# A short convolution's taps moved from VectorE to ScalarE and an accumulating transfer

## The diff under test

ScalarE makes two taps of each block, one straight into the block's place and one into a new tile `tap`. GpSimd issues a transfer that adds `tap` to the block. VectorE then adds the middle tap in place. GpSimd's list has the six `add_tap` in between the `sums`. The spectra are kept in three slots instead of four, read with overlapping slots, with the halves of `yf` swapped in exchange, and GpSimd's copies into the fourth slot are gone. TensorE's four `turn_vx` stand together ahead of `inverse(3)`.

```diff
-    def gpsimd(pool):
-        for k in range(KT):
-            pool.wait_ge(v, VALUES + k + 1)
-            pool.tensor_copy(ks[:, k, :, 3, :], ks[:, k, :, 0, :]).then_inc(twice, 1)
...
-    ks = ph.sb("ks", [P, KT, 2, 4, D])
+    ks = ph.sb("ks", [P, KT, 2, 3, D])
...
-    acc = ph.sb("acc", [P, SEQ])
+    acc, tap = ph.sb("acc", [P, SEQ]), ph.sb("tap", [P, SEQ])
...
-    STEPS = [2, 3, 2, 3, 2, 2]
+    STEPS = [1, 2, 1, 2, 1, 1]
...
+    def channels(n, par):
+        _, kind, h = ORDER[n]
+        return {"x1": vx[:, h, :], "v": acc[:, :], "x0": x0[par][:, h, :]}[kind]
...
+        def add_tap(n):
+            def stage(p, par):
+                i = 2 * p + par
+                wait(pool, tap_ticked, 6 * i + n)
+                pool.wait_ge(t0_done, 6 * i + n + 1)
+                pool.tensor_tensor(tap_tick[:, :], consts["eps"][:, 0:1], consts["eps"][:, 0:1], ALU.mult).then_inc(tap_ticked, 1)
+                pool.dma_start(channels(n, par), tap[:, :], accum_op=ALU.add).then_inc(tap_added, 16)
+            return stage
...
         def body(do):
             do(0, sums(0))
+            do(1, add_tap(0))
             do(-1, lambda p, par: back.factors(pool, consts, p, par))
+            do(1, add_tap(1))
+            do(0, sums(1))
             do(2, lambda p, par: front.factors(pool, consts, p, par))
-            do(0, sums(1))
+            do(1, add_tap(2))
             do(0, sums(2))
+            do(1, add_tap(3))
             do(0, sums(3))
+            do(1, add_tap(4))
+            do(1, add_tap(5))
             do(-1, add)
 
         front.factors(pool, consts, 0, 0)
+        add_tap(0)(0, 0)
+        add_tap(1)(0, 0)
         front.factors(pool, consts, 0, 1)
-        lf["gpsimd"](pool)
+        for n in range(2, len(ORDER)):
+            add_tap(n)(0, 0)
...
-                wait(act, cv, cv_at(i, n - 1) if n else CV * i)
-                act.activation(acc[:, :], u[:, 2:SEQ + 2], ACT.Identity, bias=sbias[:, m:m + 1],
-                               scale=sw[:, 2, m:m + 1]).then_inc(t0_done, 1)
+                if kind == "x1":
+                    wait(act, fold_done, 4 * i - 2 + 2 * h)
+                elif kind == "v":
+                    wait(act, cv, cv_at(i, 1) if h else cv_at(i - 1, 3))
+                else:
+                    wait(act, yv_done, 2 * (i - 1))
+                act.activation(channels(n, par), u[:, 2:SEQ + 2], ACT.Identity, bias=sbias[:, m:m + 1],
+                               scale=sw[:, 2, m:m + 1])
+                wait(act, tap_added, 16 * (6 * i + n))
+                act.activation(tap[:, :], u[:, 0:SEQ], ACT.Identity, scale=sw[:, 0, m:m + 1]).then_inc(t0_done, 1)
...
             do(1, keep_up(5))
+            do(1, keep_vt((0, 1)))
             do(1, first_tap(5))
-            do(1, keep_vt((0, 1)))
+            do(1, keep_vt((2, 3)))
             do(0, keep_anti)
-            do(1, keep_vt((2, 3)))
...
-                dve.wait_ge(t0_done, 6 * i + n + 1)
-                dve.scalar_tensor_tensor(acc[:, :], u[:, 1:SEQ + 1], sw[:, 1, m:m + 1], acc[:, :],
-                                         ALU.mult, ALU.add).then_inc(cv, 1)
-                dve.wait_ge(cv, base + 1)
-                dst = {"x1": vx[:, h, :], "v": acc[:, :], "x0": x0[par][:, h, :]}[kind]
-                dve.scalar_tensor_tensor(dst, u[:, 0:SEQ], sw[:, 0, m:m + 1], acc[:, :],
+                dve.wait_ge(tap_added, 16 * (6 * i + n + 1))
+                dst = channels(n, par)
+                dve.scalar_tensor_tensor(dst, u[:, 1:SEQ + 1], sw[:, 1, m:m + 1], dst,
                                          ALU.mult, ALU.add).then_inc(cv, 1)
...
-                        k_all = ks[:, k, part, :, :].rearrange("p (o s) d -> p o s d", o=2)
+                        two = ks[:, k, part, 0:2, :]
+                        k_all = bass.AP(tensor=two.tensor, offset=two.offset, ap=[two.ap[0], two.ap[1], *two.ap[1:]])
...
             do(1, turn_vx((0, 1)))
+            do(1, turn_vx((2, 3)))
             do(0, inverse(3))
-            do(1, turn_vx((2, 3)))
             do(2, turn(0))
```

More of the change, by code:

```diff
@@ L2119, in long_filter @@
     v = ph.sem("v")
-    twice = ph.sem("twice")
     LAYER = 8
@@ L2247, in vector @@
             for x, (bank, half, angle) in enumerate(HALF_TURNS):
-                last = dve.scalar_tensor_tensor(ks[:, k, bank, x // 2, :], pf[2 * (k % 2) + bank][:, half, :],
+                last = dve.scalar_tensor_tensor(ks[:, k, bank, (1, 2, 0)[x // 2], :], pf[2 * (k % 2) + bank][:, half, :],
                                                 hc[:, 3 if x // 2 == 1 else 0, k:k + 1], t1[k % 2][:, x, :],
@@ L2252, in vector @@
             yield
-    return {"sync": sync, "gpsimd": gpsimd, "scalar": scalar, "vector": vector, "tensor": tensor,
-            "done": v, "count": VALUES + KT, "twice": twice}
+    return {"sync": sync, "scalar": scalar, "vector": vector, "tensor": tensor, "done": v, "count": VALUES + KT}
 def hyena(nc, ctx, room, x_dram, y_dram, consts, grid_d, back_d, filter_args, in_w, in_b, sw_d, sb_d, out_w, outb_d):
@@ L2282, in hyena @@
     vT = ph.sb("vT", [P, KT, 2, D])
-    room.at += 2560
+    room.at += 2560 + 4096 - 32
     front = TokenNorm(ph, "front", 2 * TT)
-    tick = ph.sb("tick", [P, 1])
+    tick, tap_tick = ph.sb("tick", [P, 1]), ph.sb("tap_tick", [P, 1])
     spectra_at = room.at
@@ L2308, in hyena @@
     comb = [ph.sem(f"comb{n}") for n in range(2)]
-    ticked = ph.sem("ticked")
+    ticked, tap_ticked, tap_added = ph.sem("ticked"), ph.sem("tap_ticked"), ph.sem("tap_added")
     half = ph.sem("half")
@@ L2454, in stage @@
                 i = 2 * p + par
-                m, u = ORDER[n][0], up[n % 2]
+                m, kind, h = ORDER[n]
+                u = up[n % 2]
                 act.wait_ge(up_done, 12 * i + 2 * n + 2)
-                wait(act, cv, cv_at(i, n - 1) if n else CV * i)
-                act.activation(acc[:, :], u[:, 2:SEQ + 2], ACT.Identity, bias=sbias[:, m:m + 1],
-                               scale=sw[:, 2, m:m + 1]).then_inc(t0_done, 1)
+                if kind == "x1":
[8 more added lines that the diff above has]
+                act.activation(tap[:, :], u[:, 0:SEQ], ACT.Identity, scale=sw[:, 0, m:m + 1]).then_inc(t0_done, 1)
             return stage
@@ L2558, in stage @@
                     wait(dve, fold_done, 4 * i)
-                dve.wait_ge(t0_done, 6 * i + n + 1)
-                dve.scalar_tensor_tensor(acc[:, :], u[:, 1:SEQ + 1], sw[:, 1, m:m + 1], acc[:, :],
-                                         ALU.mult, ALU.add).then_inc(cv, 1)
-                dve.wait_ge(cv, base + 1)
-                dst = {"x1": vx[:, h, :], "v": acc[:, :], "x0": x0[par][:, h, :]}[kind]
-                dve.scalar_tensor_tensor(dst, u[:, 0:SEQ], sw[:, 0, m:m + 1], acc[:, :],
+                dve.wait_ge(tap_added, 16 * (6 * i + n + 1))
+                dst = channels(n, par)
+                dve.scalar_tensor_tensor(dst, u[:, 1:SEQ + 1], sw[:, 1, m:m + 1], dst,
                                          ALU.mult, ALU.add).then_inc(cv, 1)
                 if kind == "v":
-                    dve.wait_ge(cv, base + 2)
+                    dve.wait_ge(cv, base + 1)
                     dve.tensor_tensor(vx[:, h, :], acc[:, :], vx[:, h, :], ALU.mult).then_inc(cv, 1)
@@ L2676, in vector @@
         dve.wait_ge(rest_loaded, REST_COUNT)
-        dve.wait_ge(lf["twice"], KT)
+        dve.wait_ge(lf["done"], lf["count"])
         steps = Steps(dve, BATCH, AHEAD, BEHIND, body)
@@ L2760, in stage @@
                         for n in range(2):
-                            mm = pe.matmul(pG[h][:, r, folded(k, n), :], yf[k % 2][:, r, n, h * P:(h + 1) * P],
+                            mm = pe.matmul(pG[h][:, r, folded(k, n), :], yf[k % 2][:, 1 - r, n, h * P:(h + 1) * P],
                                            back_grid[:, n, k, :], start=k == 0 and n == 0,
```

## The computation

```python
up = jnp.einsum('bld,de->ble', u, in_w) + in_b
up = up.transpose(0, 2, 1)
uc = lax.conv_general_dilated(up, short_w[:, None, :], (1,), [(2, 2)], feature_group_count=INNER, ...)
uc = uc[..., :L] + short_b[None, :, None]          # three taps per channel
x0, x1, v = (uc[:, :D], uc[:, D:2 * D], uc[:, 2 * D:])
...                                                 # k: the long filter, made by a small network
vx = v * x1
y = jnp.fft.irfft(jnp.fft.rfft(vx, n=n) * jnp.fft.rfft(k, n=n), n=n)[..., :L]
v = y + vx * filt_bias[None, :, None]
yv = (v * x0).transpose(0, 2, 1)
return jnp.einsum('bld,de->ble', yv, out_w) + out_b
```

## Baseline

| what | value |
|---|---|
| time, median of 3 runs | 2866.85 us (2864.09 to 2867.59) |
| profiled execution, its own time | 2868.23 us |
| span of the profile | 2866.4 us |
| TensorE (PE) busy | 2735.1 us, 95% |
| VectorE (DVE) busy | 1717.1 us, 60% |
| ScalarE (ACT) busy | 1430.9 us, 50% |
| GpSimd (POOL) busy | 675.8 us, 24% |
| accumulating transfers of `hy_pm` | 64 of 512 KB, 4.9 us to land (median) |
| `hy_pm` transfers in the chain that ended last | 4% of the span |
| mean granted TensorE clock | 0.985 of full speed |

### One profiled run, no edit

The page is one execution under the profiler, slowest core; times in us unless marked ns, Lnnn a source line. Parts: engine busy times, 40 slices in busy tenths (PEclk is TensorE's granted clock), DMA queues, the critical chain, the costliest instruction groups (busy, mean ns, idle before and its releaser), DMA issues.

```text
span 2866.4 us, 43066 instructions
## 1 busy us (share of the span) xinstructions
PE 2735.1 (95%) x16100; PEld 2106.7 (73%) x16100; DVE 1717.1 (60%) x3382; ACT 1430.9 (50%) x2353; POOL 675.8 (24%) x677
## 2 busy tenths in 40 slices
PE   6999999779999999999999999999999999999997
PEld 2555555557777877878888877878787878788897
DVE  7889998667656676654434353535344444556665
ACT  4543444246554444346656555545555465545553
POOL 0344445347731121100202010111101010111122
PEclk9999999989999999999999999999999999999999
DMA  2346555636640111120101042413233134587631
GB/s 91 73 102 133 104 112 112 122 87 147 142 112 31 44 37 36 45 96 1 52 8 52 8 169 99 146 50 106 94 138 132 60 118 157 174 256 245 212 105 59
DMA packets 176442, 291.49 MB, mean 102 GB/s; under 512 B 13123, under 2 KB 137108, under 8 KB 167071
## 3 DMA queue, kind: packets, MB, share of 16 engines
q1 hardware_dynamic: 150302, 239.08, 25.3%
q0 software_dynamic: 25984, 50.34, 9.9%
HBM read 188.72 MB, written 67.11 MB: 89 GB/s over the span
## 4 chain that ended last, share of the span: by engine, by line
PE 77%; DMA 6%; DVE 5%; POOL 4%; issue 3%; ACT 3%; SPq 1%; POOLq 0%; DVEq 0%; ACTq 0%
PE t_pg L98 8%; PE t_pg L100 8%; PE t_pg L99 8%; PE t_pH L98 4%; PE t_pH L100 4%; PE t_pH L99 4%; PE t_pH L1254 4%; PE t_pH L1256 4%; PE t_pH L1255 4%; DMA hy_pm<-hy_pm 4%; PE la_pA L98 2%; POOL hy_yf L2395 2%; PE t_pT L1965 2%; PE t_pT L1933 2%; PE la_pA L100 2%
## 5 line engine op out<-in xcount | busy, mean ns | idle before, releaser
L1231 DVE TENSOR_TENSOR t_gp_lo<-t_gp_lo_whole,t_gp_hi 128x512 fp32r<-128x512 f32 x512 | 415.8, 814 | 709.2 <-ACT t_gp_hi L1226 706.7
L1221 ACT ACTIVATE t_gp_lo_whole<-t_pg,t_b 128x512 f32<-128x512 f32 x384 | 261.9, 682 | 405.5 <-PE t_pg L100 400.4
L98 PE MATMUL t_pg<-t_hp_hi,t_w_lo 128*128 128x512 f32 x1024 | 407.4, 398 | 0.0
L99 PE MATMUL t_pg<-t_hp_lo,t_w_hi 128*128 128x512 f32 x1024 | 403.4, 394 | 0.0
L100 PE MATMUL t_pg<-t_hp_hi,t_w_hi 128*128 128x512 f32 x1024 | 403.2, 394 | 0.0
L1226 ACT ACTIVATE t_gp_hi<-t_gp_lo_whole 128x512 fp32r<-128x512 f32 x512 | 323.7, 632 | 16.3
L1254 PE MATMUL t_pH<-t_w_hi,t_gp_lo 128*128 128x256 f32 x1024 | 290.4, 284 | 0.0
L1256 PE MATMUL t_pH<-t_w_hi,t_gp_hi 128*128 128x256 f32 x1024 | 287.2, 280 | 0.0
L1255 PE MATMUL t_pH<-t_w_lo,t_gp_hi 128*128 128x256 f32 x1024 | 287.1, 280 | 0.0
L98 PEld LDWEIGHTS t_pg<-t_hp_hi,t_w_lo 128*128 128x128 f32 x1024 | 193.3, 189 | 47.8 <-ACT t_gp_lo_whole L1221 10.1
L100 PEld LDWEIGHTS t_pg<-t_hp_hi,t_w_hi 128*128 128x128 f32 x1024 | 193.4, 189 | 44.7
(11 more groups left out here) (254 smaller groups left out, 5294.6 us busy)
## 6 DMA issues: line engine op xcount, KB each, us to landing
t_tw<-expert_rows_dram SPq DMA_DIRECT2D x64, 1024.0 KB, 7.3
hy_pm<-hy_pm POOLq DMA_DIRECT2D x64, 512.0 KB, 4.9
t_xres<-x_after SPq DMA_DIRECT2D x32, 512.0 KB, 5.3
t_base<-base_rows_dram SPq DMA_DIRECT2D x64, 256.0 KB, 7.6
batch_weights<-t_mw SPq DMA_DIRECT2D x64, 256.0 KB, 2.3
t_raw<-batch_weights SPq DMA_DIRECT2D x128, 128.0 KB, 6.8
hy_x<-u_dram SPq DMA_DIRECT2D x16, 512.0 KB, 6.2
hy_zy<-u_dram POOLq DMA_DIRECT2D x8, 1024.0 KB, 9.6
```

The lines of the kernel that those rows point to most:

```text
L98: pe.matmul(out, w_lo, x_hi, start=start, stop=False)
L99: pe.matmul(out, w_hi, x_lo, start=False, stop=False)
L1221: act.activation(self.g[s], self.pg[s][:, :], ACT.Gelu_apprx_tanh, bias=bias).then_inc(self.g_done, 1)
L1231: dve.tensor_tensor(self.gp[s][1][:, :], self.g[s], self.gp[s][0][:, :].bitcast(F32), ALU.subtract).then_inc(self.lo_done, 1)
```

## A guess before measuring

The prediction took GpSimd's rounds as bounding the long-convolution stage: 8 to 10 us before the last inverse plus some 6 unhidden, about 15 us for each of seven sequences, 105 us, a few more in the opening: 2975 us, range 2915 to 3030.

## On the chip

New time over old: 1.0436, so slower.

The kernel after takes 2992.09 us (median of 4 runs, 2988.82 to 2993.24) against 2867.22 us before: a ratio of 1.0436, 95% interval 1.0423 to 1.0449, or 125 us more. The profiled execution's span is 2990.7 us, its mean granted TensorE clock 0.968 (0.985 before).

What follows compares the result with a forecast made beforehand.

Steps and rivals of the forecast that it cites:

- VectorE's busy time was not what bounds the stage: Long-convolution stage: VectorE busy 75.62 of 80 us, yet the waits run mostly through GpSimd's rounds; its saved time becomes waiting.
- the last inverse transform would come 8 to 10 us later: Each sequence's GpSimd rounds: taps and normalization factors between rounds add 8 to 10 us until the last inverse transform.
- A tap ahead of a round: GpSimd's list: a tap costs 1 to 1.5 us of issue and about 4.5 us of landing before the round's transfers.
- another 6 us would not be hidden behind the last round: After the last round: taps 4 and 5 serially, twice about 6 us, of which some 6 us is not hidden.
- A few more in the opening: Opening before the loop: serial taps are exposed, a few us beyond the loop's 105 us.
- The rival way out: Tap transfers fit GpSimd's waits; TensorE's idle time recovered, 3.3 us in each of seven sequences: 2844 us; faster 0.07.
- the regrouped transposes: TensorE's transposes moved together: removes only a wait of 1 to 2 us per sequence.

## Looking back

### Why the time went up, and what the prediction had right and wrong

The forecast was 2975 us, slower by about 15 us for each of seven sequences; measured were 2992.09 us.

The main cause of the 125 us: each of the six channel blocks of a sequence now has an accumulating transfer of 512 KB in GpSimd's list, between the rounds that already set the pace of the stage (in a round, a transfer adds one half of the spectral products to the other and two additions follow), and VectorE, ScalarE and GpSimd wait for one landing after another. With only these transfers left out, and with them the third tap of the result, the kernel took 2891.89 us. What remained there came from the residual's transfer (1 MB added onto the output tile `zy`, the last item of GpSimd's list in each step): behind GpSimd's waits for the last two taps it came late, and its store held up VectorE's next output. With that transfer moved ahead of the last two taps as well, the kernel took 2861.0 us. With the old convolution put back it took 2859.66.

The loss has two parts. When the old convolution was kept and six transfers of the same size were issued at the same places with no computation waiting for them, the kernel took 2917.62 us: 58 us over the old convolution. There the spectral rounds' own transfers landed later, and the residual's transfer came late, so that its store held up the next output; with the residual moved ahead (2901.92 us), about 40 us stayed. The rest, about 73 us, is what waiting for the landings adds: 1.0436 against 1.0183 of the time before. It may be some 90 us, counted from the 2901.92, as the late store hardly shows in the change itself: VectorE waited for it 7.0 us in the stretch 200:520, against 43.2 us in the kernel of 2917.62. A second tap tile, which lets a tap be made while the last one is still landing, gave about 38 of these back (2953.6 us) at the same volume. The parts were measured in different kernels and need not add up exactly. How the 40 us split between the queue and GpSimd's issue (some 0.9 us for each tap's transfer) was not separated.

Point by point:

- That VectorE's busy time was not what bounds the stage was right. It was busy 75.6 of 80 us, almost as much as TensorE, but the chain of waits ran through GpSimd's rounds (a transfer, then two additions). In the kernel without transfers and with the residual moved ahead VectorE had one tap less per block, and the time equalled that of the old convolution (2861.0 against 2859.66 us).
- That the last inverse transform would come 8 to 10 us later was close, and partly by luck: counted from the output projection it came at 51.8 us before and 63.2 after, 11.4 us later. A tap ahead of a round was taken to put a full landing of 4.5 us ahead of that round's transfers; it delayed them by 1.8 to 2.3 us (4.5 to 6.4 and 6.8), but in three rounds, some 6 us. Another 3.3 us came from the second round's start, at 26.9 instead of 23.6 us after the projection: GpSimd waits there until block 0 has landed and block 1's tap is made. The other 2 us lie in the longer work between the rounds, where the normalization factors now stand.
- That another 6 us would not be hidden behind the last round was right: from that inverse to the next output projection it took 11.2 us before and 16.95 after. In all, a loop step lost 16.1 us (112.7 us in seven steps) where 15 were forecast.
- "A few more in the opening" was the step that failed in size: the sum left about 3 us for it, and up to the first forward transform 15.2 us were lost. Between 40 and 102 us VectorE waited 26.4 us for taps to land, and the work on the long filter that stands behind these taps in its list came late: TensorE waited 7.7 and 4.8 us for it.
- The granted clock was left out altogether. The mean granted clock fell from 0.985 to 0.968. All eight output projections now come after a wait of 3.2 to 6.7 us (before, the last one alone did), and their 32 matmuls took 8.8 to 10.2 us; before, the first seven took 7.07. As far as that is on the chain, it is 2 to 3 us of the 16 lost per loop step; this was not tested by itself.
- The rival way out, transfers that fit into GpSimd's idle time so that TensorE's idle time comes back (2844 us), did not happen: transfers that no computation waited for still cost about 40 us, with the residual's transfer ahead of the last two.
- That the regrouped transposes would remove a wait of 1 to 2 us per sequence fits: with the old convolution put back, TensorE's wait ahead of its transposes (1.3 us per sequence before) was gone, and five output projections came some 1.6 us closer together. The kernel gained less, 0.2%, and the spectra in three slots were part of that kernel too.

The Trainium skill, "DMA: Bandwidth & Descriptors", section "SWDGE vs HWDGE vs iDMA", says that a transfer that accumulates is issued from GpSimd; by that page the taps had no other list to stand in, and no run here tried one. The Trainium skill, "DMA: Bandwidth & Descriptors", section "Anatomy of one DMA", gives a fixed part of about 2 us and bytes at 436 GB/s, an estimate of 3.2 us for 512 KB; for the taps' transfers the trace has 4.5 us at the least and a median of 4.7, so the measured figure is the one to plan with.

### What to carry to other kernels

Replacing 1.3 us of arithmetic on a busy engine by a transfer did not pay here, because the chain waited for its landing: one landing took 4.7 us, and a single tile between two of them made them add up. Even transfers that nothing waited for cost about 40 us, by what they delayed. Before moving work off an engine because it is 95% busy, look at the chain: if it runs through another engine's list in program order, ask what the change puts into that list, and also what then comes late behind it (here a residual's transfer, whose store held up the next output). A kernel with the transfers left out, whose result then lacks a term, can be timed before the full move is built. Here it took 2861.0 us with the residual moved ahead, no less than the 2859.66 of the old convolution: there was nothing to gain.

### What the hardware showed that was not expected

TensorE's granted clock fell within single waits, here of 5.0 and 6.2 us. The stretches of the trace after (start:end and width in us; busy us of TensorE, its weight loads, VectorE, ScalarE, GpSimd, with instructions; granted clock, DMA share, GB/s) around one output projection:

```profile
248.00:251.00 3.00, 3.00 (x14) 1.56 (x12) 0.95 (x1) 0.00 (x0) 0.00 (x0) 1.00 0.90 129
251.00:256.00 5.00, 0.04 (x1) 0.00 (x0) 5.00 (x8) 1.09 (x2) 0.00 (x0) 0.82 1.11 173
256.00:259.00 3.00, 2.95 (x7) 2.41 (x8) 3.00 (x3) 0.00 (x0) 0.65 (x2) 0.50 0.47 159
259.00:262.00 3.00, 3.00 (x10) 2.45 (x10) 1.52 (x2) 0.00 (x0) 1.38 (x3) 0.66 0.97 242
262.00:265.60 3.60, 3.60 (x19) 3.16 (x18) 1.98 (x3) 0.00 (x0) 0.00 (x0) 1.00 0.97 276
```

The timeline after shows what the two largest waits of that sequence did to the work behind them (start us, us, engine, line, operation, idle before and its releaser):

```profile
256.05 9.62 PE L2802 MATMUL hy_pG<-hy_wo,hy_yp 128*128 128x256 f32 x32 [5.01 <-DVE hy_yp L2643]
...
306.89 6.35 PE L2787 MATMUL hy_pG<-hy_back_grid,hy_yf 128*128 128x256 f32 x16 [6.16 <-POOL hy_yf L2395]
```

After 5.0 us with nothing to do TensorE starts at half clock (0.50, which is 1.2 of 2.4 GHz), and the full clock is back in the third stretch of work. Behind the second wait the granted clock is 0.50 as well, in the 3 us from 306.90. The same groups take 7.07 and 3.7 us at full clock. So each of these two waits cost about 2.6 us on top of its own length. The Trainium skill, "TensorE: Matmul & The Clock Gate", Part 1, says that the throttled state is the default and that activity releases it; this trace agrees, with 0.50 just behind the wait and 1.00 from 262.00 on, with TensorE busy all the while but for 0.05 us.

Also unexpected: the price of a transfer in its neighbours' landings. The second to fourth round's transfers landed after about 4.5 us before, and after 5.9 to 7.9 us in one sequence of the kernel with the old convolution, six added transfers per sequence that no computation needs, in the same queue, and the residual ahead of the last two. The DMA share in its stretch 240:320 was 0.71, against 0.58 without these transfers.
